# Layer-norm scale and bias on ScalarE, and two additions to the residual made by accumulating transfers

### What is the reference?

```python
# conv part, on rows of T = 128 steps, DI = 512 channels, DS = 16 states
u = silu(causal_conv4(ln_c(x) @ W_in_x)); z = ln_c(x) @ W_in_z
dt = softplus(dt_raw @ W_dt.T + b_dt); A = -exp(A_log)
h[t] = h[t-1] * exp(dt[t] * A) + dt[t] * B[t] * u[t]        # for each of 16 states
y[t] = sum_s h[t, s] * C[t, s] + D * u[t]
o = (y * silu(z)) @ W_out.T
o = (o - mean(o)) / sqrt(var(o) + 1e-5)                      # LN_O
x1 = x + o * gamma + beta
# expert part
t = (x1 - mean(x1)) / sqrt(var(x1) + 1e-5)                   # LN_T
w = softmax(mean_over_batch(t) @ Wr + br)
out = x1 + sum_e w[e] * (relu(bn2(relu(bn1(t @ W1[e])) @ W2[e])) @ Wo[e] + bo[e])
# ln_c(x) = (x - mean(x)) / sqrt(var(x) + 1e-6)              # LN_C
```

### What does the change do?

ScalarE makes the scale as exp(-0.5 * ln(var / 256 + eps)) and the bias with four small activations, straight after the squares (LN_O in step 5, LN_T in step 9, LN_C in step 13). GpSimd's four small operations for each norm go away. The addition of beta becomes an accumulating transfer from the row of beta, broadcast, and the addition of gamma * o_n an accumulating transfer from o_n to t_acc, issued in step 7 after the first half's yacc transfer; t_ready now counts its landing. The unused outputs of LN_T's statistics go to o_n instead of t_t.

```diff
--- before.py
+++ after.py
@@ -26,7 +26,6 @@
 NB, T, NN, DM = 2, 128, 64, 256
 DI, DS, TAPS, RANK = 512, 16, 4, 16
 NE = 8
-ROOT_DM = DM ** 0.5
 KC, DC = DM // P, DI // P
 GN = 2
 TILES = NB * GN
@@ -80,7 +79,7 @@
         ident_s = sb("ident_s", [P, P])
         a_neg = vec[:, V_ALOG:V_WCONV].rearrange("p (d s) -> p d s", d=DC)
         bn = sb("bn", [P, 2, 2, NE, KC])
-        consts = sb("consts", [P, 6, TILES])
+        consts = sb("consts", [P, 4, TILES])
         half_bn = sb("half_bn", [P, NE * KC])
 
         x_in = sb("x_in", [P, TILES, DM])
@@ -102,7 +101,7 @@
         ln_sum = sb("ln_sum", [P, 3, TILES])
         ln_mean = sb("ln_mean", [P, 3, TILES])
         ln_var = sb("ln_var", [P, 3, TILES])
-        ln_tmp = sb("ln_tmp", [P, 3, 2, TILES])
+        ln_tmp = sb("ln_tmp", [P, 3, TILES])
         ln_scale = sb("ln_scale", [P, 3, TILES])
         ln_bias = sb("ln_bias", [P, 3, TILES])
         lg = sb("lg", [P, GN, NE])
@@ -143,8 +142,8 @@
                   "dt_ready"])
         skip_ready, dtu_ready, z_ps, zs_ready = map(sem, ["skip_ready", "dtu_ready", "z_ps", "zs_ready"])
 
-        gated, op_ps, o_copied, affine, t_ready, tt_ps, tt_ready, lg_ps, lg_step, sm_exp, w_done = map(
-            sem, ["gated", "op_ps", "o_copied", "affine", "t_ready", "tt_ps", "tt_ready", "lg_ps", "lg_step", "sm_exp", "w_done"])
+        gated, op_ps, o_copied, beta_added, affine, t_ready, tt_ps, tt_ready, lg_ps, lg_step, sm_exp, w_done = map(
+            sem, ["gated", "op_ps", "o_copied", "beta_added", "affine", "t_ready", "tt_ps", "tt_ready", "lg_ps", "lg_step", "sm_exp", "w_done"])
         ln_summed[1] = o_copied
 
         l1_ps, l2_ps, l3_ps, h1_ready, h2_ready, y_done = map(
@@ -221,7 +220,7 @@
                         load_c(k, par, s + 1)
                     if mix and s == 1:
                         if not first(k, 2):
-                            sp.wait_ge(t_ready, f)
+                            sp.wait_ge(t_ready, 16 * f)
                         if not first(k, 3):
                             sp.wait_ge(stored, 16 * (f - 1))
                         sp.dma_start(tiled(t_acc[1 - par]), x_rows(xv, f)).then_inc(res_loaded, 16)
@@ -475,20 +474,32 @@
 
                 act.wait_ge(ln_summed[idx], TILES * (g + 1))
                 act.activation(ln_mean[:, idx, :], ln_sum[:, idx, :], ACT.Identity,
-                               scale=-1.0 / (DM * ROOT_DM)).then_inc(ln_centre[idx], 1)
+                               scale=-1.0 / DM).then_inc(ln_centre[idx], 1)
                 act.wait_ge(ln_centre[idx], g + 1)
                 for tile in range(TILES):
-                    ins = act.activation(by_tile(unused)[:, tile, :], tiles[:, tile, :], ACT.Square,
-                                         scale=1.0 / ROOT_DM, bias=ln_mean[:, idx, tile:tile + 1],
+                    ins = act.activation(unused[:, tile, :], tiles[:, tile, :], ACT.Square,
+                                         bias=ln_mean[:, idx, tile:tile + 1],
                                          accum_out=ln_var[:, idx, tile:tile + 1])
                 ins.then_inc(ln_spread[idx], 1)
 
+            def scale_and_bias(idx, g):
+                act.wait_ge(ln_spread[idx], g + 1)
+                act.activation(ln_tmp[:, idx, :], ln_var[:, idx, :], ACT.Ln, scale=1.0 / DM,
+                               bias=consts[:, idx, 0:1]).then_inc(ln_step[idx], 1)
+                act.wait_ge(ln_step[idx], 2 * g + 1)
+                act.activation(ln_scale[:, idx, :], ln_tmp[:, idx, :], ACT.Exp, scale=-0.5).then_inc(ln_step[idx], 1)
+                act.wait_ge(ln_step[idx], 2 * g + 2)
+                for tile in range(TILES):
+                    ins = act.activation(ln_bias[:, idx, tile:tile + 1], ln_mean[:, idx, tile:tile + 1], ACT.Identity,
+                                         scale=ln_scale[:, idx, tile:tile + 1])
+                ins.then_inc(ln_affine[idx], 1)
+
             def by_tile(a):
                 return a[:, :, :].rearrange("p c (h d) -> p (c h) d", d=DM)
 
             def statistics(idx, g, tiles, unused):
                 for tile in range(TILES):
-                    act.activation(by_tile(unused)[:, tile, :], tiles[:, tile, :], ACT.Identity,
+                    act.activation(unused[:, tile, :], tiles[:, tile, :], ACT.Identity,
                                    accum_out=ln_sum[:, idx, tile:tile + 1]).then_inc(ln_summed[idx], 1)
                 centre_and_spread(idx, g, tiles, unused)
 
@@ -577,8 +588,9 @@
                     if mix and s == 5:
                         copy_out(0)
                     if mix and s == 9:
-                        act.wait_ge(t_ready, f + 1)
-                        statistics(LN_T, f, t_acc[1 - par], t_t[1 - par])
+                        act.wait_ge(t_ready, 16 * (f + 1))
+                        statistics(LN_T, f, t_acc[1 - par], o_n)
+                        scale_and_bias(LN_T, f)
                     decays(s, 1)
                     if project and s == 0:
                         copy_xt(1)
@@ -609,7 +621,8 @@
                     if project and s < DC:
                         first_tap(s)
                     if mix and s == 5:
-                        centre_and_spread(LN_O, f, o_n, t_t[1 - par])
+                        centre_and_spread(LN_O, f, o_n, by_tile(t_t[1 - par]))
+                        scale_and_bias(LN_O, f)
                     if mix and s == 6:
                         normalise(LN_O, f, o_n, o_n).then_inc(ln_out[LN_O], 1)
                     if project and s in (7, 8):
@@ -619,7 +632,7 @@
                         act.wait_ge(relu_done, DC * p + 2 * n + 2)
                         act.activation(e2, e2, ACT.Exp, scale=-1.0).then_inc(e_ready, 1)
                         act.wait_ge(e_ready, 2 * p + n + 1)
-                        act.activation(w2, e2, ACT.Identity, scale=-1.0, bias=consts[:, 5, 0:1]).then_inc(w_ready, 1)
+                        act.activation(w2, e2, ACT.Identity, scale=-1.0, bias=consts[:, 3, 0:1]).then_inc(w_ready, 1)
                     if mix and s == 9:
                         normalise(LN_T, f, o_n, t_acc[1 - par]).then_inc(ln_out[LN_T], 1)
                     if project and s == 10:
@@ -636,7 +649,8 @@
                         ins.then_inc(skip_ready, 1)
                     if ahead and s == 13:
                         act.wait_ge(x_loaded, 16 * (k + 3))
-                        statistics(LN_C, k + 2, x_in, t_t[par])
+                        statistics(LN_C, k + 2, x_in, by_tile(t_t[par]))
+                        scale_and_bias(LN_C, k + 2)
                     if ahead and s == 14:
                         normalise(LN_C, k + 2, x_in, x_in).then_inc(ln_out[LN_C], 1)
                     if scan and s >= DS - 2:
@@ -645,7 +659,9 @@
 
             exp_and_ln()
             act.wait_ge(x_loaded, 16)
-            statistics(LN_C, 0, x_in, t_t[0])
+            statistics(LN_C, 0, x_in, by_tile(t_t[0]))
+            act.wait_ge(set_pool, 1)
+            scale_and_bias(LN_C, 0)
             normalise(LN_C, 0, x_in, x_in).then_inc(ln_out[LN_C], 1)
             act.wait_ge(set_dve, 2)
             act.activation(a_neg[:, :, :], a_neg[:, :, :], ACT.Exp).then_inc(set_act, 1)
@@ -663,7 +679,7 @@
                 dve.wait_ge(l3_ps, 2 * NE * q + 2 * e + half + 1)
                 if e == 0:
                     dve.wait_ge(w_done, q + 1)
-                    dve.wait_ge(t_ready, q + 1)
+                    dve.wait_ge(t_ready, 16 * (q + 1))
                 else:
                     dve.wait_ge(y_done, 2 * NE * q + 2 * (e - 1) + half + 1)
                 acc = t_acc[par][:, :, :].rearrange("p (b n) d -> p b n d", b=NB)[:, :, half, :]
@@ -810,21 +826,8 @@
 
         @block.gpsimd
         def _(pool):
-            def scale_and_bias(idx, g):
-                pool.wait_ge(ln_spread[idx], g + 1)
-                pool.tensor_tensor(ln_tmp[:, idx, 0, :], ln_var[:, idx, :], consts[:, 1 + idx, :], ALU.add)
-                pool.tensor_tensor(ln_tmp[:, idx, 1, :], ln_mean[:, idx, :], consts[:, 4, :],
-                                   ALU.mult).then_inc(ln_step[idx], 1)
-                pool.wait_ge(ln_step[idx], 2 * g + 1)
-                pool.tensor_tensor(ln_scale[:, idx, :], ln_tmp[:, idx, 0, :], consts[:, 0, :],
-                                   ALU.pow).then_inc(ln_step[idx], 1)
-                pool.wait_ge(ln_step[idx], 2 * g + 2)
-                pool.tensor_tensor(ln_bias[:, idx, :], ln_tmp[:, idx, 1, :], ln_scale[:, idx, :],
-                                   ALU.mult).then_inc(ln_affine[idx], 1)
-
             def body(k, par, project=False, scan=False, mix=False, experts=False):
                 p, f = k + 1, k - 1
-                ahead = project and not (isinstance(k, int) and k == NG - 2)
                 def product(g, s, half):
                     i, h = DS * g + s, hbuf[s % 2][:, two(half), :]
                     if half == 0:
@@ -860,15 +863,10 @@
                                    for c in (R_GAMMA, R_BETA))
```

(24 more changed lines are left out.)

### Where does the old version spend its time?

One profiled execution on the slowest core, in us unless ns is written; L12 is line 12 of the kernel. 1 busy time (PEld: TensorE's weight loads), 2 busy tenths in 40 slices (PEclk: granted clock), 3 DMA queues, 4 the chain that ended last, 5 costly groups with the idle time before them and its releaser, 6 DMA issues.

```text
span 4945.0 us, 45551 instructions
## 1 busy us (share of the span) xinstructions
PE 4125.9 (83%) x13184; PEld 2397.2 (48%) x13184; DVE 4477.6 (91%) x5290; ACT 3561.6 (72%) x6434; POOL 3992.4 (81%) x2681
## 2 busy tenths in 40 slices
PE   3358888888888888888888888888888888888899
PEld 1125455455555455555455545455545545555555
DVE  4989999999999999999999999999999999999951
ACT  4667777777777777777787777788777777777653
POOL 3888888888888888888888888888888888888860
PEclk7669999999999999999999999999999999999999
DMA  4887778778778878778878778878777877777850
GB/s 137 177 170 166 161 170 176 167 165 170 162 166 176 173 161 173 165 163 172 175 162 173 164 160 174 175 167 171 163 162 170 178 168 166 165 161 164 174 111 9
DMA packets 262507, 801.34 MB, mean 162 GB/s; under 512 B 31264, under 2 KB 31536, under 8 KB 253552
## 3 DMA queue, kind: packets, MB, share of 16 engines
q0 software_dynamic: 156672, 604.05, 62.1%
q1 hardware_dynamic: 105584, 194.39, 13.4%
HBM read 176.52 MB, written 17.83 MB: 39 GB/s over the span
## 4 chain that ended last, share of the span: by engine, by line
DVE 26%; POOL 23%; issue 16%; ACT 12%; DMA 12%; PE 11%; SPq 0%; POOLq 0%; DVEq 0%; ACTq 0%
POOL hbuf L834 15%; DMA yacc<-hbuf 12%; DVE hbuf L712 11%; DVE dbu_ps L702 6%; DVE dtu L688 4%; PE f_ps L257 4%; ACT da L470 3%; POOL yacc L844 3%; PE r_ps L310 2%; PE r_ps L299 2%; DVE t_acc L670 2%; ACT dtu L590 2%; DVE dtu L751 2%; PE f_ps L291 1%; POOL o_n L867 1%
## 5 line engine op out<-in xcount | busy, mean ns | idle before, releaser
L834 POOL TENSOR_TENSOR hbuf<-hbuf,c_s 128x1024 f32<-128x1024 f32 x1024 | 2724.9, 2661 | 26.2 <-DVE hbuf L712 25.6
L712 DVE TENSOR_TENSOR_SCAN hbuf<-da,dbu_ps 128x512 f32<-128x512 f32 x2048 | 2377.6, 1201 | 181.8 <-DMA yacc<-hbuf 173.7
L470 ACT ACTIVATE da<-dt,vec 128x508 f32<-128x508 f32 x2048 | 1347.2, 708 | 22.2 <-DVE hbuf L712 21.3
L844 POOL DMA_DIRECT2D yacc<-hbuf x1024 | 907.0, 886 | 555.2 <-POOL hbuf L834 281.8
L257 PE MATMUL f_ps<-t_t,w_s 128*128 128x512 f32 x2048 | 1088.6, 667 | 297.3 <-DVE t_acc L670 273.4
L702 DVE TENSOR_TENSOR dbu_ps<-dtu,b_ps 128x512 f32<-128x512 f32 x2048 | 1315.6, 681 | 2.7 <-PE b_ps L252 0.7
L510 ACT ACTIVATE h<-f_ps,bn 128x512 f32<-128x512 f32 x1024 | 784.6, 769 | 678.5 <-PE f_ps L257 675.6
L291 PE MATMUL f_ps<-wo_s,h 128*128 128x256 f32 x4096 | 1041.8, 383 | 0.9 <-ACT h L510 0.9
L257 PE MATMUL f_ps<-h,w_s 128*128 128x512 f32 x2048 | 937.8, 595 | 27.9 <-DVE t_acc L670 27.1
L291 PEld LDWEIGHTS f_ps<-wo_s,h 128*128 128x128 f32 x4096 | 744.5, 192 | 195.8 <-issue 114.6
L257 PEld LDWEIGHTS f_ps<-t_t,w_s 128*128 128x128 f32 x2048 | 412.0, 208 | 809.4 <-issue 406.0
(11 more groups left out here) (87 smaller groups left out, 3390.3 us busy)
## 6 DMA issues: line engine op xcount, KB each, us to landing
yacc<-hbuf POOLq DMA_DIRECT2D x1024, 512.0 KB, 5.7
c_s<-c_hbm SPq DMA_DIRECT2D x512, 256.0 KB, 3.6
dt<-yacc POOLq DMA_DIRECT2D x32, 1024.0 KB, 10.0
dt<-zs POOLq DMA_DIRECT2D x32, 1024.0 KB, 10.1
x_in<-in_x SPq DMA_DIRECT2D x32, 512.0 KB, 6.0
t_acc<-in_x SPq DMA_DIRECT2D x32, 512.0 KB, 6.2
out_y<-t_acc SPq DMA_DIRECT2D x32, 512.0 KB, 5.8
w_s<-in_w SPq DMA_DIRECT2D x2, 2048.0 KB, 9.8
```

The source lines that it names most:

```text
L470: ins = act.activation(by_time(da[s % 2][:, d, :], 1), by_time(dt[par][:, d, :], 1), ACT.Exp, scale=a_neg[:, d, s:s + 1])
L712: dve.tensor_tensor_scan(hbuf[s % 2][:, c, :], da[s % 2][:, c, :], dbu_ps[:, c % 2, :], 0.0, ALU.mult, ALU.add).then_inc(scan_done, 1)
L834: pool.tensor_tensor(h, h, c, ALU.mult).then_inc(hp_done, 1)
L844: pool.dma_start(y, h, accum_op=ALU.add).then_inc(y_moved[half], 16)
```

### How long did it take before?

| | us |
|---|---|
| time, median of 3 runs | 4947.89 |
| time of the profiled execution | 4947.23 |
| its span | 4945.0 |
| VectorE busy | 4477.6 (91%) |
| TensorE (matmul) busy | 4125.9 (83%) |
| GpSimd busy | 3992.4 (81%) |
| ScalarE busy | 3561.6 (72%) |
| software-issued transfers (q0), share of 16 DMA engines | 62.1% |

### What happened to the run time?

About level: a run takes 0.42% more time than it did.

The changed kernel takes 4967.9 us (median of 5, 4963.68 to 4972.06) against 4947.8 us, a ratio of 1.0042 with a 95% interval of 1.0027 to 1.0056. It is slower by about 20 us, where 64 us less had been forecast.

A forecast was written before the change was run, and what follows sets the result against it. It took a ring in which GpSimd cannot keep up with VectorE to bound mid-stage. Net 2 us per stage, 31 x 2 = 62 us, with 2 us from the start, gave 4947.9 - 64 = 4884 us, range 4805 to 4962.

The forecast's parts named there:

- a ring: Mid-stage, GpSimd cannot keep up with VectorE; hbuf halves come free only after multiply and yacc transfer; VectorE waits 173.7 us.
- That part of the relief would be lost at the gamma multiply: At GpSimd's gamma multiply of o_n, the 4.60 us stall and first scale-and-bias group only become a wait: no gain.
- That what is left would shorten VectorE's waits for the yacc transfers by some 2 us a stage: Behind the gamma multiply, some 1.7 us and 2.8 us come off GpSimd; net 2 us per stage.
- the two waits that the forecast was worked out from: VectorE's yacc waits: that of 1.18 us grows by 1 to 2 us, that of 2.48 us should nearly vanish.
- That this is gained time: Over the span, the net 2 us per stage counts as time won: 31 x 2 = 62 us.
- That the transfers might be the danger: Beta transfer, in 1 KB pieces, and t_acc transfer might crowd the yacc transfers; part of the way to a slower kernel.
- The strongest way to the other side: Transfers crowd yacc transfers and ScalarE's microsecond delays VectorE's rows: costs 1 us a stage net, 4979 us; chance of slower 0.13.

### Why was the prediction wrong?

The change moved scale and bias of three layer norms from GpSimd to ScalarE and made two of GpSimd's additions accumulating transfers. The kernel became 0.42% slower, where 1.3% faster was forecast. The main cause is ScalarE's added work, 120.8 us of busy time: it delays TensorE's expert products and the decays, and VectorE waits for those.

The prediction had a ring in charge of the middle of a stage: VectorE scans into a buffer, GpSimd multiplies it, a transfer adds it into yacc, and only then is the buffer free again. VectorE waited 173.7 us in all for these yacc transfers. From there the prediction took four steps.

**That part of the relief would be lost at the gamma multiply: right.** GpSimd's stall of 4.60 us on LN_O's squares came back as a wait of 4.59 us at the multiply of o_n by gamma. And with the transfers kept, moving LN_O alone to ScalarE brought nothing, 0.9952 of the time before against 0.9946 with no norm moved.

**That what is left would shorten VectorE's waits for the yacc transfers by some 2 us a stage: right in number, and in part by luck.** They fell from 173.7 to 92.2 us, 2.5 us in each of 32 stages. But lightening GpSimd is not all of it. With nothing taken off GpSimd and only the same small activations added to ScalarE they fell too, to 139.2 us, as VectorE had by then waited elsewhere; and with GpSimd lighter by the two additions alone they rose, to 202.3 us. Of the two waits that the forecast was worked out from, the first grew by 0.48 us where 1 to 2 were expected, and the second shrank by 1.59 where it should nearly vanish: 1.11 us net, not 2. LN_C's group, which also left GpSimd, had no term in the sum.

**That this is gained time: wrong, and it decides the result.** The step took the ring for the only thing that holds VectorE, and asked of ScalarE's new work only whether it delays GpSimd; the other waits it put at nothing. ScalarE was 72% busy, but it works through a fixed order in which decays, expert activations and norms alternate, and TensorE's expert products wait for the expert activations. In the changed kernel VectorE waited 139.8 us more for TensorE and ScalarE (77.0 of it for expert products, 34.3 for the logits), against 81.5 us less for yacc transfers and 37.4 us less busy time; this gives 20.9 us more, and the span grew by 19.8.

Runs show the cause from both sides. With scale and bias back on GpSimd and the two transfers kept, the kernel took 0.9946 of the time before; with scale and bias on ScalarE and the additions back on GpSimd 1.0072; with both, as changed, 1.0042. With nothing taken off GpSimd and only the same small activations added to ScalarE it took 1.0044; with those activations done twice in the changed kernel 1.0159. ScalarE's room before the change was smaller than its idle share: of 119.3 us added to ScalarE in the kernel before, its waits for GpSimd's scale and bias took up 71.0, and 23 us showed in the time.

**That the transfers might be the danger: wrong in the sum.** The strongest way to the other side had the beta and the t_acc transfer crowd the yacc transfers, and ScalarE's microsecond delay the rows. Both came, and both were small. The yacc waits were higher with the two transfers than without, 202.3 against 173.7 us with scale and bias on GpSimd and 92.2 against 56.9 with them on ScalarE, but the kernel was faster each time, by 0.54% and 0.3%. The rows cost VectorE 13.0 us more. What outweighed the longer yacc waits was VectorE's own busy time, 35.2 us less with the transfers alone. The correction pass over 128x2048 went from a mean of 3909 to 2920 ns and a 128x16 product of the softmax from 1482 to 286 ns, while the product into dtu over 128x2048 went up, from 2908 to 4119 ns. The prediction had no term for that. That it comes of what GpSimd runs beside these operations is argued and not shown, but for the one case below.

The loss is not a price per norm. With the transfers kept, scale and bias of none of the norms on ScalarE took 0.9946 of before, of LN_O alone 0.9952, of LN_C alone 0.9916, of LN_T alone 0.9899, of LN_C and LN_T 1.0024, of all three 1.0042 (the last is the changed kernel, in which LN_T's unused outputs go to another tile). Any one norm fitted; the one pair that was run did not. One reason that one fits can be read: with the transfers alone ScalarE had waited 34.2 us for GpSimd's LN_C and 29.8 us for its LN_T, and its own work takes the place of such a wait.

With the second norm three things came together. The chain of ScalarE and TensorE made up 68% of the chain of work that ended last (43 to 63% with one). VectorE was 31.8 us busier than with LN_T alone, and its small softmax product, held behind GpSimd where it had slipped through, took 47.8 us more. And TensorE, idle for 3.16 us ahead of a group of matmuls, ran them at half its clock; 26 such groups took over 2.6 us, against 7 with LN_T alone. How the step of 65 us from one to two norms divides between the three stays open.

The Trainium skill, page "SBUF — State Buffer", section "Who interferes with whom", says that a VectorE instruction with two SBUF inputs contends with a GpSimd instruction that reads SBUF, the one that issues first keeping the shared port pair for the whole of itself. The trace with two norms agrees: the 128x16 product took 2.17 us when a GpSimd pass of 2.34 us had started 0.2 us ahead, ending with it. With LN_T alone the trace differs in one point: the product took 0.17 us, from 2541.79, although a 128x4 operation of GpSimd's that reads SBUF is recorded from 2540.97 to 2542.01. There the measurement decides, and not every such neighbour holds VectorE.

### What carries over to other kernels?

When a change moves work from a leading engine to one with idle time, look at what waits for the second engine in turn: idle share is a poor measure of room if another engine waits for most of its instructions. Part of the room is the time for which the second engine now waits for the very answer that it will make itself. Move it piece by piece, each timed alone and then in pairs; here the two transfers alone were faster by 0.54%, with any one norm moved as well by 0.5 to 1.0%, and with two norms moved slower by 0.24%. A wait that shrinks is a gain only if no other wait of the same engine, in the same stretch, grows by as much.

### What did the runs show of the hardware?

A very small ScalarE activation is not free: with a 128x1 output and a scale read from a tile it took 279 ns (median), so four of them for one bias cost 0.85 us, more than the logarithm (298 ns) and the exponential (205 ns) together. The Trainium skill, page "ScalarE: Activation LUTs", section "What ACT_TABLE_LOAD costs", states 186 ns as the fixed part and about 93 ns more for each scale or bias that is a pointer, that is read from a tile. The trace agrees within 20 ns, with 205 ns where neither is one and 279 where one is.

A VectorE product of 16 elements a partition took from 174 to 3031 ns in the changed kernel. Where it was followed, what GpSimd ran beside it made the difference. The reading rests on the two timelines of two norms and of one; the other executions were not followed one by one. Such spreads in the durations of single operations are where VectorE's busy time changed by 35 us without a change to VectorE's work.

TensorE's granted clock was 0.51, about half, in the stretch after TensorE had waited 3.16 us for ScalarE, in the kernel with two norms moved, and 1.00 after a wait of 0.76 us with one. The mean over the span was 0.929 to 0.934 in all ten runs with two norms, against 0.941 to 0.946 with LN_T alone. For the changed kernel it does not explain the loss: its runs had 0.934 to 0.939 and those of the kernel before 0.934 to 0.944, and with ScalarE's small work done twice it was 0.937 to 0.939, no lower, while the time was 58 us longer.
